# A sorting network of three interleaved lists, and a softmax shared by GpSimd, ScalarE and VectorE

## The edit

The 192 positions are taken as three interleaved lists of 64 (positions 0, 3, 6, ...; 1, 4, 7, ...; 2, 5, 8, ...). 21 stages sort all three lists at once. Seven stages merge the first two lists into their upper 96 of 128, and eight merge the third into it. There are 36 stages as before. Summed over the stages, a group's network compares 2349 pairs of positions (2430 before) and writes the high position of 2255 (2334 before). In the stages before, 32 to 96 pairs were compared; now also 32 to 96, with other sizes in between. In the last stage each of the two predicated copies is split by plane, so VectorE has four instructions there.

The sorted 96 lie in an order in which even ranks and odd ranks are apart after GpSimd's reads, and the rows of the expert weights are permuted to match. The softmax is done in other pieces: GpSimd subtracts the largest key (four instructions in each tile, at stages 1 and 2 of the next), ScalarE takes one exponential for each group of 8 experts at stage 3 in place of 16 with a sum each, VectorE sums each group (two instructions after stage 4), and GpSimd's four payload products are cut by group and by parity of rank instead of by four experts. The expected begin of the experts' matmuls is worked out from the new stages by the unchanged formula.

```diff
-STAGES = merge_exchange(D, K0)
+LISTS = 3
+LONG = D // LISTS
+HALF0 = K0 // 2
+def three_lists():
+    def joined(j):
+        return LISTS * (j // 2) + j % 2
+    def third(j):
+        return LISTS * j + 2
+    stages = [("run", LISTS * d, LISTS * start, LISTS * length, LISTS * stride, blocks, alive)
+              for d, start, length, stride, blocks, alive in merge_exchange(LONG, LONG)]
+    steps = [1 << k for k in range(LONG.bit_length() - 2, -1, -1)]
+    merges = [("pair", 0, 1, [(LISTS * i, LISTS * i + 1) for i in range(LONG)])]
+    merges += [("pair", e, 1, [(LISTS * i + 1, LISTS * (i + e)) for i in range(LONG - e)]) for e in steps]
+    merges += [("last", 0, 2, [(joined(j), third(j)) for j in range(LONG)])]
+    merges += [("last", e, 2, [(third(j), joined(j + e)) for j in range(min(LONG, K0 - e))]) for e in [LONG] + steps]
+    live, needed = {f(j) for f in (joined, third) for j in range(HALF0)}, []
+    for kind, e, length, pairs in reversed(merges):
+        used = [c for c in pairs if live & set(c)]
+        alive = sum(j in live for _, j in used)
+        assert used == pairs[:len(used)] and all(j in live for _, j in used[:alive])
+        live |= {i for c in used for i in c}
+        needed.append((kind, e, 0, length, 0, len(used) // length, -(-alive // length)))
+    return stages + needed[::-1]
+STAGES = three_lists()
...
+                wires = flat.rearrange("p k (i x) -> p k i x", x=LISTS * n)
+                if kind == "pair":
+                    low = wires[:, :, 0:blocks, n:2 * n] if d else wires[:, :, 0:blocks, 0:n]
+                    high = wires[:, :, d:d + blocks, 0:n] if d else wires[:, :, 0:blocks, n:2 * n]
+                    return low, high, low[:, :, 0:alive], high[:, :, 0:alive]
+                third = wires[:, :, 0:2 * blocks, 2 * n:]
+                if d == 0:
+                    low = wires[:, :, 0:blocks, 0:2 * n]
+                    return low, third, low[:, :, 0:alive], third[:, :, 0:2 * alive]
+                if d > 1:
+                    high = wires[:, :, d // 2:d // 2 + blocks, 0:2 * n]
+                else:
+                    after = flat[:, :, n:n + blocks * LISTS * n].rearrange("p k (i c r) -> p k i c r", c=LISTS, r=n)
+                    high = after[:, :, :, 0:LISTS:2, :]
+                return third, high, third[:, :, 0:2 * alive], high[:, :, 0:alive]
...
+            def parts(stage):
+                return ((0,), (1,)) if stage[0] == "last" and stage[1] == 1 else ((0, 1),)
+            def part_of(ap, ks):
+                return ap[:, ks[0]] if len(ks) == 1 else ap
+            def kept(t, g, k, part):
+                wires = pairs[t % 2][g][:, k, 0:D * per_group(t)].rearrange("p (i c r) -> p r i c", c=LISTS, r=per_group(t))
+                return wires[:, :, 0:HALF0 // 2, 0:2] if part == 0 else wires[:, :, 0:HALF0, 2:3]
+            def shares(t, g, part):
+                n = per_group(t)
+                x = weight[:, g * n:(g + 1) * n, part * HALF0:(part + 1) * HALF0]
+                return x.rearrange("p r (i c) -> p r i c", c=2 - part)
...
-                    def weight_payload(t, quarter):
+                    def shift(t, g, part):
 
                         n = per_group(t)
-                        some = NG * n // 4
-                        g, r = slot_of(t, quarter * some)
-                        pool.wait_ge(exped, t * E0 + (quarter + 1) * some)
-                        nc.gpsimd.tensor_tensor(weight[:, quarter * some:(quarter + 1) * some, :],
-                                                weight[:, quarter * some:(quarter + 1) * some, :],
-                                                ranks(t, g)[:, 1, 0:K0, r:r + some].rearrange("p c r -> p r c"),
-                                                ALU.mult).then_inc(used, 1)
+                        if t:
+                            pool.wait_ge(weighed, t * EPAIRS)
+                        dst = shares(t, g, part)
+                        top = pairs[t % 2][g][:, 0, 0:n].unsqueeze(2).unsqueeze(3)
+                        nc.gpsimd.tensor_tensor(dst, kept(t, g, 0, part), spread(top, list(dst.shape)),
+                                                ALU.subtract).then_inc(shifted, 1)
+                    def weight_payload(t, g, part):
+                        pool.wait_ge(exped, t * NG + g + 1)
+                        pool.wait_ge(summed_up, t * NG + g + 1)
+                        dst = shares(t, g, part)
+                        nc.gpsimd.tensor_tensor(dst, dst, kept(t, g, 1, part), ALU.mult).then_inc(used, 1)
 
                     for t in range(RT):
                         for s, stage in enumerate(STAGES):
                             for g in range(NG):
-                                low, high, blocks, span = places(t, g, stage)
                                 if s == 0:
                                     pool.wait_ge(keys, t * EPAIRS + (g + 1) * EPAIRS // NG)
                                 if t or s:
                                     pool.wait_ge(swapped, max(0, t * STEP + s * NG + g - 1))
-                                by = less_by[g][:, 0:blocks * span].rearrange("p (b x) -> p b x", b=blocks)
-                                nc.gpsimd.tensor_tensor(by, high[:, 0], low[:, 0], ALU.subtract).then_inc(compared, 1)
+                                low, high, _, _ = places(t, g, stage)
+                                nc.gpsimd.tensor_tensor(less_by[g][:, 0:columns(t, stage)[0]], high[:, 0], low[:, 0],
+                                                        ALU.subtract).then_inc(compared, 1)
+                                if t and s in (1, 2):
+                                    shift(t - 1, s - 1, g)
                             if t and 5 <= s < 9:
-                                weight_payload(t - 1, s - 5)
+                                weight_payload(t - 1, (s - 5) // 2, (s - 5) % 2)
                     pool.wait_ge(swapped, RT * STEP)
-                    for quarter in range(4):
-                        weight_payload(LAST, quarter)
+                    for g in range(NG):
+                        for part in range(2):
+                            shift(LAST, g, part)
+                    for g in range(NG):
+                        for part in range(2):
+                            weight_payload(LAST, g, part)
...
+                    def exponentials(t, g):
                         n = per_group(t)
-                        act.wait_ge(swapped, (t + 1) * STEP)
-                        for g in range(NG):
-                            last = nc.scalar.activation(negated[:, g * n:(g + 1) * n], ranks(t, g)[:, 0, 0, :], ACT.Copy,
-                                                        scale=-1.0)
-                        last.then_inc(less, 1)
-
-                    def exponentials(t, first, end):
-
-                        act.wait_ge(less, t + 1)
-                        for k in range(first, end):
-                            g, r = slot_of(t, k)
-                            nc.scalar.activation(weight[:, k, :], ranks(t, g)[:, 0, 0:K0, r], ACT.Exp,
-                                                 bias=negated[:, k:k + 1],
-                                                 accum_out=weight_sum[:, k:k + 1]).then_inc(exped, 1)
+                        act.wait_ge(shifted, 2 * (t * NG + g + 1))
+                        nc.scalar.activation(weight[:, g * n:(g + 1) * n, :], weight[:, g * n:(g + 1) * n, :],
+                                             ACT.Exp).then_inc(exped, 1)
...
+                            if (s, g) in ((3, 0), (3, 1)):
+                                exponentials(t - 1, g)
...
+                                nc.scalar.activation(held[g][:, :, 0:moved], low, ACT.Copy).then_inc(marked, 1)
...
+                    def add_up(t, g):
+                        n = per_group(t)
+                        dve.wait_ge(exped, t * NG + g + 1)
+                        nc.vector.tensor_reduce(weight_sum[:, g * n:(g + 1) * n], weight[:, g * n:(g + 1) * n, :], AX.X,
+                                                ALU.add).then_inc(summed_up, 1)
                     def invert(t):
 
-                        dve.wait_ge(exped, t * E0 + NG * per_group(t))
+                        dve.wait_ge(summed_up, (t + 1) * NG)
...
-                                nc.vector.copy_predicated(low, spread(flags.unsqueeze(1), [P, 2, blocks, span]),
-                                                          high).then_inc(lowered, 1)
+                                for ks in parts(stage):
+                                    mask = flags if len(ks) == 1 else spread(flags.unsqueeze(1), [P, 2, cols])
+                                    last = nc.vector.copy_predicated(part_of(low, ks), mask, part_of(high, ks))
+                                last.then_inc(lowered, 1)
                                 dve.wait_ge(lowered, done + 1)
-                                nc.vector.copy_predicated(high[:, :, 0:alive],
```

(96 more changed lines are left out.)

## The computation

```python
pe = jax.nn.softmax(posembed @ pos_w + pos_b, axis=-1)
y = _moe_mlp(hidden_states, sg_w, su_w, sd_w)
for i in range(E):                                   # E = 16 experts
    gate_feature = hidden_states * pe[i] @ gate_w + gate_b
    gate_weight, gate_idx = jax.lax.top_k(gate_feature, K)      # 96 of 192, in falling order
    gate_weight = jax.nn.softmax(gate_weight, axis=-1)
    gathered = jnp.take_along_axis(hidden_states, gate_idx, axis=-1)
    y = y + _moe_mlp(gathered * gate_weight, eg_w[i], eu_w[i], ed_w[i])
```

## Where the time went without the edit

| what | value |
|---|---|
| median of three runs | 2676.89 us |
| the profiled execution's own time | 2675.84 us |
| its span in the profile | 2674.2 us |
| VectorE busy | 1989.1 us, 74% of the span |
| ScalarE busy | 1579.0 us, 59% |
| TensorE matmuls busy | 1463.1 us, 55% |
| GpSimd busy | 958.7 us, 36% |
| predicated copies into low positions (L1302), 648 | 833.1 us, mean 1286 ns |
| predicated copies into high positions (L1305), 648 | 798.9 us, mean 1233 ns |
| key subtractions (L927), 648 | 824.3 us, mean 1273 ns |
| copies aside (L1230), 648 | 658.7 us |
| masks (L1232), 648 | 386.3 us |

### Profiler output for the unedited kernel

How to read it: one execution, slowest core, us unless ns; L and a number is a source line. 1 busy time by engine, 2 the same in 40 slices (tenths; PEclk the granted TensorE clock), 3 DMA queues, 4 the chain that set the end, 5 groups by cost and what they waited for, 6 DMA issues and landing times. The chain is left out here.

```text
span 2674.2 us, 25419 instructions
## 1 busy us (share of the span) xinstructions
PE 1463.1 (55%) x7802; PEld 1179.6 (44%) x7802; DVE 1989.1 (74%) x2215; ACT 1579.0 (59%) x2813; POOL 958.7 (36%) x825
## 2 busy tenths in 40 slices
PE   6898110254244354254254254344578899569994
PEld 4665000243233243243243243233568677458883
DVE  4673899999999999999999999999962376301111
ACT  1232676877876877877877876877861333123341
POOL 1100445545545545545545545544530000121112
PEclk7755555566576566566566566576655755579997
DMA  3001400011011011011011011011111000156662
GB/s 94 1 0 47 133 0 0 0 27 45 0 36 36 0 35 37 0 36 36 0 36 36 0 36 36 0 36 36 27 45 45 1 0 0 70 190 240 245 253 85
DMA packets 51119, 132.40 MB, mean 50 GB/s; under 512 B 8744, under 2 KB 31118, under 8 KB 46671
## 3 DMA queue, kind: packets, MB, share of 16 engines
q1 hardware_dynamic: 33918, 59.06, 8.1%
q0 software_dynamic: 8192, 68.12, 6.7%
q10 hardware_dynamic: 8912, 4.09, 0.6%
HBM read 115.18 MB, written 16.07 MB: 49 GB/s over the span
## 5 line engine op out<-in xcount | busy, mean ns | idle before, releaser
L927 POOL TENSOR_TENSOR moe_less_by<-moe_pairs 128x512 f32<-128x512 f32 (+11 forms) x648 | 824.3, 1273 | 1040.4 <-DVE moe_pairs L1305 843.7
L1302 DVE COPY_PREDICATED moe_pairs<-moe_swap,moe_pairs 128x1024 f32<-128x1024 int32 (+11 forms) x648 | 833.1, 1286 | 61.6 <-ACT moe_swap L1232 59.9
L1305 DVE COPY_PREDICATED moe_pairs<-moe_swap,moe_held 128x1024 f32<-128x1024 int32 (+13 forms) x648 | 798.9, 1233 | 22.3
L1230 ACT ACTIVATE moe_held<-moe_pairs 128x1024 f32<-128x1024 f32 (+13 forms) x648 | 658.7, 1017 | 228.7 <-DVE moe_pairs L1305 226.0
L1232 ACT ACTIVATE moe_swap<-moe_less_by 128x512 f32<-128x512 f32 (+11 forms) x648 | 386.3, 596 | 162.8 <-POOL moe_less_by L927 158.6
L944 PE MATMUL moe_gate_ps<-early_gate_e,normed 97*128 97x384 f32 (+1 forms) x272 | 192.9, 863 | 497.5 <-ACT moe_picked_t L1144 358.8
L944 PEld LDWEIGHTS moe_gate_ps<-early_gate_e,normed 97*128 97x128 f32 (+1 forms) x272 | 78.3, 317 | 559.1 <-issue 409.7
L981 PEld LDWEIGHTS moe_mlp_ps<-moe_picked_t,moe_expert_w 96*96 96x96 f32 x1088 | 212.1, 253 | 60.1 <-issue 37.3
L981 PE MATMUL moe_mlp_ps<-moe_picked_t,moe_expert_w 96*96 96x128 f32 (+1 forms) x1088 | 224.0, 379 | 17.0 <-DVE moe_product L1261 16.9
L998 PE MATMUL moe_total_ps<-moe_product,moe_expert_w 96*96 96x128 f32 (+1 forms) x1152 | 179.7, 325 | 82.1 <-DVE moe_product L1261 82.1
L998 PEld LDWEIGHTS moe_total_ps<-moe_product,moe_expert_w 96*96 96x96 f32 x1152 | 172.6, 212 | 83.8 <-DVE moe_product L1261 83.8
(11 more groups left out here) (229 smaller groups left out, 2069.7 us busy)
## 6 DMA issues: line engine op xcount, KB each, us to landing
ex_w<-in_ex_w POOLq DMA_DIRECT2D x34, 1764.5 KB, 9.8
moe_expert_w<-in_expert_w SPq DMA_DIRECT2D x72, 576.0 KB, 4.3
x_slots<-zeros SPq DMA_DIRECT2D x1, 4992.0 KB, 17.3
y_slots<-zeros SPq DMA_DIRECT2D x1, 4992.0 KB, 33.3
ex_x<-x_slots POOLq DMA_DIRECT2D x34, 96.0 KB, 7.5
y_slots<-ex_y ACTq DMA_DIRECT2D x34, 96.0 KB, 1.7
patches<-in_patches SPq DMA_DIRECT2D x2, 864.0 KB, 9.1
out<-ex_h_rows SPq DMA_DIRECT2D x2, 384.0 KB, 3.1
```

The costliest lines, as they stand in the source:

```text
L927: nc.gpsimd.tensor_tensor(by, high[:, 0], low[:, 0], ALU.subtract).then_inc(compared, 1)
L1230: nc.scalar.activation(dst, low[:, :, 0:alive], ACT.Copy).then_inc(marked, 1)
L1302: nc.vector.copy_predicated(low, spread(flags.unsqueeze(1), [P, 2, blocks, span]), high).then_inc(lowered, 1)
L1305: nc.vector.copy_predicated(high[:, :, 0:alive], spread(flags[:, 0:alive].unsqueeze(1), [P, 2, alive, span]), aside).then_inc(swapped, 1)
```

## Forecast, written ahead of the run

VectorE was taken to bound the sorting. Fewer elements -48, split last stage +5, sums +16, last tile's softmax -2 and stalls about 0 gave -29 us, so 2648 us, range 2628 to 2668.

## Timing with the edit

The edit saved 1.6% of the run time.

The kernel after takes 2633.47 us (median of four runs, 2631.69 to 2636.31) where the kernel before takes 2677.15 us; the ratio is 0.984, with a 95% interval of 0.9828 to 0.9852. It is faster by 1.6%, 43.7 us. The profiled executions have spans of 2632.2 and 2674.2 us.

What follows compares the result with a forecast made beforehand.

Steps and rivals of the forecast that it cites:

- Fewer elements: VectorE's predicated copies in the sorting network: 2560 fewer elements a group at 1.11 ns each, 2.8 us a group, -48 us.
- the split last stage: Last network stage on VectorE: four copies of 384 elements instead of two of 768, +0.27 us a group, +5 us.
- the stalls: VectorE's waits where a small stage precedes a larger one: -3 to +5 us in all, taken as about 0.
- the sums: VectorE's added softmax sums of 768 elements each: about 0.95 us each, +16 us over 17 groups.
- VectorE sets the pace: Middle of the sorting: VectorE busy 153.9 of 160 us, ScalarE 125.7, GpSimd 81.2; VectorE's work sets the change's price.
- buys nothing directly: ScalarE's shorter softmax: off the path, so no direct gain was counted for it.
- The last tile's softmax: Softmax of the last tile, which nothing hides: may save 2 us.
- The way to the other side: Merge stages' strided runs make copies or subtractions a tenth dearer, masks late: 2.5 us a group, 42 us, 2690 us; slower 0.07.

## Afterwards

### Why the prediction was right, and where it was wrong

The forecast was 2648 us, range 2628 to 2668, and 2633.5 us was measured: the direction is right and the time lies inside the range, but the gain is 44 us where 29 were forecast. Three terms were missed. Fewer elements and the split last stage were to bring 43 us and brought about 22; the stalls were put at about 0 and brought about 23; the sums were to cost 16 us and cost about 6. The first two misses nearly cancel, so that the forecast came this near is in part luck.

**Main cause.** The sorting network makes the whole gain. With the new network alone, and the softmax of before, the kernel took 2630.2 us; with the new softmax alone, and the network of before, 2675.8 us, against 2677.1. With the old softmax in both, the new network shortens the sort by 45.7 us (1706.9 to 1661.2 us from the first to the last of VectorE's predicated copies). Half of it is copy work: the copies' own time falls by 18.8 us, and 3.6 us of what is left lie side by side in the split copies, together about 22 us. The other half, about 23 us, is stalls: 18.5 us less idle time of VectorE, and 4 us of overlap between its consecutive instructions that is no longer lost at a wait.

**VectorE sets the pace: right.** In the stretch from 700 to 1900 us it is busy 1153.7 of 1200 us in the kernel before and 1171.2 after. ScalarE lost 69 us of busy time; giving it the old softmax back moved the whole kernel by -3 us.

**Fewer elements, -48 us, with +5 us for the split last stage: mis-sized.** The copies' own time fell by 18.7 us in the kernel after, the split included, where the sum had 43. The elements did go away, but the rest became dearer: in the merge stages a predicated copy of 768 elements takes about 1.03 us, where it took 0.98 us in the last stages of the kernel before. The forecast priced every layout by one slope and named the layout as a risk only. The layout is the main reason: with the merge stages' runs of 8 elements laid 16 apart in place of 24 (and runs of 16 laid 32 apart in place of 24), at the same number of elements, the copies fell by 18.9 us, all of it in the 13 stages so changed, and the kernel to 2617.9 us. What the other 5 us of the 24 are is open. The split itself was priced too high, since its two halves overlap: from the start of the first copy to the end of the last the split stage takes 2.15 us, the stage ahead of it with two copies of 768 elements 2.06, so the split costs some 0.1 us a group and under 2 us in all.

The Trainium skill (Vector Engine (DVE) Microarchitecture Reference, section 5.2) gives built-in instructions 1.0417 ns for a 128-lane column of 32-bit elements and says of runs of at least two adjacent words, starting on an 8-byte boundary, that between "such runs any hop is free". The first is near this trace: from 384 to 768 elements a copy of the kernel before grows from 570 to 985 ns, 1.08 ns an element. The second does not hold for the predicated copies here, 1.02 against 0.97 us by the hop between runs of 8 words; the measurement decides.

**Stalls, about 0: wrong, by 23 us.** The forecast saw the stalls behind small stages (0.97 us in one place) but took the new network's steps from 48 to 72 or 96 pairs as no better than the old ones from 32 to 64. They are much better. Behind a stage of 32 pairs the other group's copies last 1.4 us and the next mask needs 2.0 us, so VectorE waits 0.64 us, and loses the overlap of 0.1 us besides, at four places in each tile (behind stages 4, 11, 16 and 22, counted from 0). Behind 48 pairs the copies last 2.0 us and the mask of 72 pairs needs 2.1 us: with the new network alone VectorE waits 0.26 us behind stage 4. Behind stages 11, 16 and 22 nothing is left, but there a second thing helps: in tiles 2 to 8 an expert's product of 0.40 us now falls into the gap, and with the old network none did at these places. The products are placed by an estimate of when the stages begin, so the new stages moved them. No run separates the two; by the 0.26 us and the overlap of 0.1 us, the products account for some 5 or 6 us at stages 11 and 16, an estimate. Behind stage 7 the payload product still holds up the subtraction: on average over tiles 2 to 8 VectorE's idle time there falls from 1.03 to 0.48 us. One place got worse, the start of a tile, from 0.45 to 1.02 us on the same average, since a tile now opens with 96 pairs in place of 64. That stalls of this kind are worth so much was shown by themselves: with the kernel before, its copies untouched, and half of the masks left out in the six stages behind small ones, the sort took 28.7 us less and the kernel 2644.8 us.

**The sums, +16 us: right in size, more than half of it hidden.** VectorE's 18 sums take 16.1 us, 0.94 us each for 768 elements. The new softmax with its sums lengthens the sort by only 6.4 us with the old network and 6.3 with the new. The two sums of a tile stand behind stage 4, where VectorE would in part have waited, and with the new network ScalarE's shorter queue takes VectorE's idle time at stage 3 from 0.77 us down to 0.23 on average over tiles 2 to 8. So it is not true that ScalarE's lighter load "buys nothing directly"; it pays for part of the sums.

**The last tile's softmax, -2 us: right.** From the end of the sort to the experts' last update it is 74.3 us before and 71.9 after.

**The way to the other side** was a tenth on copies of runs out of every 24 elements. The mechanism exists, at half the size (1.03 against 0.98 us): it cost 14.8 us of the sort, where 42 had been named. GpSimd's subtractions, named beside it, did not get dearer (384 elements took 1004 ns at this spacing and 1005 at the other).

### What to carry to other kernels

Where one engine prepares a stage's work while another works on the other half, price the schedule stage by stage: the preparation of stage s+1 against the work of stage s. Equal stages hide it, a small stage in front of a large one does not, and the sum of elements says nothing of that. Work of the busiest engine that stands in such a hole is free as far as the hole reaches, so look for the hole before charging it. Moving the experts' products into the holes of the old network would be the cheap test of that; it was not tried. Price a strided form by a row with the same runs and the same spacing, not by a slope over other layouts.

### What the runs showed of the hardware that was not expected

A predicated copy on VectorE (32-bit, 768 elements in runs of 8, mask in PSUM) took 0.97 us with the runs 16 elements apart and 1.02 us with them 24 apart. Contiguous operands were not the cheapest either: 768 elements in stage 2 of the kernel after, one block of 384 in each plane, took 1.01 to 1.03 us, and in the kernel before 1536 elements took 1.88 us in stage 3, in blocks of 256, and 1.78 us in stage 28, in runs of 8; what ran beside these copies was not the same. GpSimd's subtraction of 384 elements took 1005 and 1004 ns at the two spacings. What in the memory or the engine causes this was not tried and stays open.
